# A depthwise and grouped convolution as 128-row products in three column tiles, with shifted copies reloaded through DRAM

## The diff under test

The convolution of every batch becomes 18 products in three column tiles of 32 output channels. A product's 128 rows are 32 channels at four shifts, so that nine taps take three products (taps 0 to 3, 4 to 7, and 8 with zero weights for the other three shifts). The shifted rows are made by DMA: six stores write the padded batch to DRAM, and four loads, one for each shift, bring it back to 32 partitions each. ScalarE issues them one and four steps after the copy of the batch. The weights are replicated on four groups of 32 partitions by 24 small products at the front, and multiplied by the taps on GpSimd. The taps on ScalarE, the additions on GpSimd and the merging on VectorE are gone. In the first layer ScalarE adds the bias into x ahead, and VectorE adds the scaled PSUM result to x in one operation.

```diff
     KW, PAD = 9, 4
-    SPREAD, SPREAD_BATCHES = 6, 5
+    SHIFTS, QUAD = 4, 32
+    TAP_AT = (0, 4, 5)
     SP_ = S + 2 * PAD
...
-        taps = view(at, CH, [KC, SPREAD, S])
-        qpad = view(at + KC * SPREAD * S, CH + 1, [KC, NB, SP_])
-        catt = view(at + KC * SPREAD * S + SW, CH + 1, [KC, TOK])
+        SHIFTED = SP_ - SHIFTS + 1
+        XS = C // QUAD * SP_
+        shifted = [view(at + i * XS, P, [C // QUAD, SP_]) for i in range(2)]
+        qpad = view(at + 2 * XS, CH + 1, [KC, NB, SP_])
+        catt = view(at + 2 * XS + SW, CH + 1, [KC, TOK])
...
         v_rows = dram("v_rows", (NB * SP_, C))
+        x_cols = dram("x_cols", (NB, C * SP_))
...
-        TAPS_AT = 45
+        STORE_COLS, LOAD_COLS = 1, 4
         NORM_AT, TURN_AT = (42, 54, 66, 78, 90, 98, 104), (43, 55, 67, 79, 91, 101)
-        POINT_AT, GATE_AT = (64, 76, 88, 100, 109), (65, 77, 89, 101)
-        PART_AT = (107,)
-        TAP_ADDS = KC * SPREAD // 2 + 2 * KC
+        POINT_AT, GATE_AT = (52, 64, 76, 88, 100, 109), (53, 65, 77, 89, 101)
         LAST_STEP = NB * NH + TAIL
         KERN_AT, MAXIMA_AT, EXPONENTS_AT, WEIGHTS_AT = (85, 103), (86, 105), (87, 106), (89, 108)
         VALUES_AT = (84, 87, 92, 98)
         HALVES_AT = (92, 95, 101, 104)
-        MERGE_AT = (90,)
-        CONV_PARTS = 3
-        CONV_BANK, KERN_BANK, VALUES_BANK, FINAL_BANK = {4: 7, 5: 4, 6: 7, 7: 4}, 0, 1, 6
+        CONV_BANK, KERN_BANK, VALUES_BANK, FINAL_BANK = {5: 7, 6: 4, 7: 7}, 0, 1, 6
...
-        SLIDING = [("stats", 7), ("values", 4), ("part", (5, 1)), ("finish", 0), ("slide", 4), ("part", (5, 2)), ("gate", 4), ("turn", 6),
-                   ("values", 5), ("slide", 5), ("part", (6, 0)), ("second", 2), ("norm", 7), ("gate", 5), ("turn", 7), ("finish", 1),
-                   ("part", (6, 1)), ("slide", 6), ("kernels", 2), ("range", 2), ("part", (6, 2)), ("maxima", 2), ("round", 2), ("slide", 7),
-                   ("exponents", 2), ("values", 6), ("weights", 2), ("second", 3), ("part", (7, 0)), ("range", 1), ("gate", 6), ("finish", 2),
-                   ("part", (7, 1)), ("part", (7, 2)), ("slide", 9), ("slide", 8), ("second", 4), ("values", 7), ("sum", 6), ("gate", 7),
-                   ("kernels", 3), ("final_norm", 0), ("final_norm", 1), ("finish", 3), ("maxima", 3), ("exponents", 3), ("sum", 8),
-                   ("weights", 3), ("final", 0), ("slide", 11), ("final", 1), ("slide", 10), ("second", 5), ("final_norm", 2),
+        SLIDING = [("stats", 7), ("values", 4), ("finish", 0), ("slide", 4), ("turn", 6), ("columns", 6), ("gate", 5), ("values", 5),
+                   ("spread", 6), ("slide", 5), ("second", 2), ("norm", 7), ("turn", 7), ("columns", 7), ("finish", 1), ("point", 6),
+                   ("spread", 7), ("slide", 6), ("kernels", 2), ("gate", 6), ("range", 2), ("maxima", 2), ("round", 2), ("slide", 7),
+                   ("point", 7), ("exponents", 2), ("values", 6), ("weights", 2), ("second", 3), ("gate", 7), ("range", 1), ("finish", 2),
+                   ("kernels", 3), ("slide", 9), ("maxima", 3), ("slide", 8), ("exponents", 3), ("second", 4), ("values", 7), ("sum", 6),
+                   ("weights", 3), ("final_norm", 0), ("final_norm", 1), ("finish", 3), ("sum", 8),
+                   ("final", 0), ("slide", 11), ("final", 1), ("slide", 10), ("second", 5), ("final_norm", 2),
...
-        loads.append((dw_sb[:, :, :], A["L2_attn_dw_w"].rearrange("(k p) a n -> p k (a n)", p=CH)))
+        for n in range(SHIFTS):
+            loads.append((dw_rep[n * QUAD:(n + 1) * QUAD, :, 0:KW - n],
+                          dap("L2_attn_dw_w", n, [[KW, QUAD], [QUAD * KW, C // QUAD], [1, KW - n]])))
...
         for kc in range(KC):
-            prep.append((pw_blk[:, kc, :, :].rearrange("p n d -> p (n d)"), CH, CH, pw_t[:, kc, :]))
...
-        N_PREP = len(prep)
+        N_PREP = len(prep) + 1
+        REP_BANK = 7
...
-            for kc in range(KC):
-                for k in range(SPREAD, KW):
-                    pool.tensor_scalar(merged[:, kc, k - SPREAD, :], pw_t[:, kc, :], dw_sb[:, kc, k:k + 1], None, ALU.mult)
+            pool.wait_ge(prep_ready, N_PREP)
+            for g, k in enumerate(TAP_AT[:2]):
+                step(pool.tensor_tensor(conv_w[:, g, :, :], pw_rep[:, :, :], dw_rep[:, :, k:k + 1].to_broadcast([P, C // QUAD, QUAD]), ALU.mult))
+            step(pool.memset(conv_w[:, 2, :, :], 0.0))
+            last_quad = slice(P - QUAD, P)
+            step(pool.tensor_tensor(conv_w[last_quad, 2, :, :], pw_rep[last_quad, :, :],
+                                    dw_rep[last_quad, :, TAP_AT[2]:TAP_AT[2] + 1].to_broadcast([QUAD, C // QUAD, QUAD]), ALU.mult))
...
-            def add_taps(b):
-                pool.wait_ge(sp_taps, b + 1)
-                half, wide = SPREAD // 2, KC * SPREAD // 2
-                for kc in range(KC):
-                    for n in range(half):
-                        pool.tensor_tensor(taps[:, kc, n, :], taps[:, kc, n, :], taps[:, kc, half + n, :], ALU.add).then_inc(sp_depth, 1)
-                norm_power(b + 2)
-                pool.wait_ge(sp_depth, TAP_ADDS * b + wide)
-                for kc in range(KC):
-                    pool.tensor_tensor(taps[:, kc, 0, :], taps[:, kc, 0, :], taps[:, kc, 1, :], ALU.add).then_inc(sp_depth, 1)
-                pool.wait_ge(sp_depth, TAP_ADDS * b + wide + KC)
-                for kc in range(KC):
-                    pool.tensor_tensor(catt[0:CH, kc, b * S:(b + 1) * S], taps[:, kc, 0, :], taps[:, kc, 2, :], ALU.add).then_inc(sp_depth, 1)
-            for b in range(SPREAD_BATCHES):
-                add_taps(b)
+            for b in range(2, NB - 1):
...
+            for u in range(C // QUAD):
+                kc, t = divmod(u, CH // QUAD)
+                mine = slice(t * QUAD, (t + 1) * QUAD)
+                for n in range(SHIFTS):
+                    last = nc.tensor.matmul(ps[n * QUAD:(n + 1) * QUAD, REP_BANK, u * QUAD:(u + 1) * QUAD],
+                                            pw_blk[:, kc, :, :].rearrange("p n d -> p (n d)")[:, mine], ident[0:CH, mine],
+                                            start=True, stop=True, tile_position=(0, n * QUAD))
+            last.then_inc(front_tr, 1)
...
-                after(pe, sp_ca, min(b - 1, 4))
+                after(pe, sp_ca, min(b, 5))
...
-            def pointwise(b):
+            def convolve(b):
                 pe.wait_ge(sp_ones, 1)
-                pe.wait_ge(sp_depth, TAP_ADDS * (b + 1))
-                if b in CONV_BANK:
+                pe.wait_ge(cols_loaded[b % 2], 16 * SHIFTS * (b // 2 + 1))
+                if b not in CONV_BANK:
+                    pe.wait_ge(att.added, b + 3)
+                    pe.wait_ge(ln2.ut_ready, ln2.first + b + 3)
+                elif CONV_BANK[b] == 4:
+                    pe.wait_ge(att.o_copied, 3 * NB)
+                else:
                     pe.wait_ge(att.mx_ready, NB * NH)
-                else:
-                    pe.wait_ge(att.added, b + 4)
-                    pe.wait_ge(ln2.ut_ready, ln2.first + b + 4)
+                    pe.wait_ge(sp_ca, b - 1)
                 for kc in range(KC):
-                    bank = ps[0:CH, CONV_BANK.get(b, 6), kc * S:(kc + 1) * S]
-                    for k in range(SPREAD, KW):
-                        nc.tensor.matmul(bank, merged[:, kc, k - SPREAD, :], qpad[0:CH, kc, b, k:k + S], start=k == SPREAD, stop=False)
-                    last = nc.tensor.matmul(bank, pw_t[:, kc, :], catt[0:CH, kc, b * S:(b + 1) * S], start=False, stop=True)
+                    for g, at in enumerate(TAP_AT):
+                        for t in range(CH // QUAD):
+                            u = kc * CH // QUAD + t
+                            last = nc.tensor.matmul(ps[t * QUAD:(t + 1) * QUAD, CONV_BANK.get(b, 6), kc * S:(kc + 1) * S], conv_w[:, g, u, :],
+                                                    shifted[b % 2][:, u, at:at + S], start=g == 0, stop=g == len(TAP_AT) - 1,
+                                                    tile_position=(0, t * QUAD))
                 last.then_inc(sp_conv, 1)
-            def convolve(what):
-                b, part = what
-                if part == 0:
-                    pe.wait_ge(sp_merged, 1)
-                    pe.wait_ge(ln2.ut_ready, ln2.first + b + 3)
-                    if b == 5:
-                        pe.wait_ge(att.o_copied, 3 * NB)
-                    else:
-                        pe.wait_ge(sp_ca, b - 1)
-                steps = [(kc, k) for kc in range(KC) for k in range(KW)]
-                each = len(steps) // CONV_PARTS
-                for kc, k in steps[part * each:(part + 1) * each]:
-                    last = nc.tensor.matmul(ps[0:CH, CONV_BANK[b], kc * S:(kc + 1) * S], merged_all[:, kc, k, :],
-                                            qpad[0:CH, kc, b, k:k + S], start=k == 0, stop=k == KW - 1)
-                if part == CONV_PARTS - 1:
-                    last.then_inc(sp_conv, 1)
...
```

(103 more changed lines are left out.)

## What the kernel has to compute

```python
out = jnp.einsum('bchw,oc->bohw', out, zc_w) + zc_b.reshape(1, -1, 1, 1)
return jnp.transpose(out, (0, 2, 3, 1)) * scale
...
x = x + _L0_conv_ref(_gn(x), ...)
```

```python
H, K = (12, 9)
IPG = D // H
PAD = (K - 1) // 2
...
dw = jax.lax.conv_general_dilated(x, dw_w, window_strides=(1,), padding=[(PAD, PAD)], feature_group_count=d, ...)
dwg = dw.reshape(b, H, IPG, l)
pw = jnp.einsum('bhil,hoi->bhol', dwg, pw_w).reshape(b, d, l) + pw_b[None, :, None]
conv_attn = pw.transpose(0, 2, 1) * query
kern = jnp.einsum('blhi,hki->blhk', conv_attn.reshape(b, l, H, IPG), ak_w) + ak_b.reshape(H, K)
w = jax.nn.softmax(kern, axis=-1)
v = query @ pt_w.T + pt_b
out = jnp.einsum('blkhd,blhk->blhd', winh, w).reshape(b, l, d)   # winh: 9 shifted windows of v
```

## Where the time went without the edit

| | |
|---|---|
| median of 3 runs | 542.75 us (541.55 to 549.31) |
| span of the profiled execution, slowest core | 540.6 us |
| TensorE busy | 429.8 us, 80% |
| TensorE weight loads | 312.8 us, 58% |
| VectorE busy | 376.0 us, 70% |
| ScalarE busy | 239.7 us, 44% |
| GpSimd busy | 162.5 us, 30% |
| TensorE on the chain that ended last | 46% |
| VectorE on that chain | 23% |

### Its profile

How to read it: one execution, slowest core, us unless ns; L and a number is a source line. 1 busy time by engine, 2 the same in 40 slices (tenths; PEclk the granted TensorE clock), 3 DMA queues, 4 the chain that set the end, 5 groups by cost and what they waited for, 6 DMA issues and landing times.

```text
span 540.6 us, 7538 instructions; the slowest of 8 cores (530.5 to 540.6 us)
## 1 busy us (share of the span) xinstructions
PE 429.8 (80%) x2545; PEld 312.8 (58%) x2545; DVE 376.0 (70%) x855; ACT 239.7 (44%) x494; POOL 162.5 (30%) x206
## 2 busy tenths in 40 slices
PE   3379899989898898899987879977528473885997
PEld 3243346459675666576775668877513162453896
DVE  4899735756486577867759888979377887873432
ACT  3445541143155356778666113142247690661331
POOL 5110111512024200532551975769411161000100
PEclk9656869788869699999997979999876867767799
DMA  5400004654856624550045358263005300600000
GB/s 131 104 5 1 0 0 129 209 171 144 270 172 207 180 68 129 148 149 3 2 127 148 123 159 285 82 212 133 0 1 160 74 0 5 173 0 2 0 2 16
DMA packets 36146, 52.97 MB, mean 98 GB/s; under 512 B 6374, under 2 KB 32060, under 8 KB 35084
## 3 DMA queue, kind: packets, MB, share of 16 engines
q1 hardware_dynamic: 34108, 48.95, 30.8%
q10 hardware_dynamic: 2000, 3.54, 2.1%
HBM read 37.42 MB, written 12.44 MB: 92 GB/s over the span
## 4 chain that ended last, share of the span: by engine, by line
PE 46%; DVE 23%; SPq 8%; POOL 7%; ACT 6%; issue 5%; DMA 4%; ACTq 0%; DVEq 0%; POOLq 0%
PE ps L1208 6%; PE ps L1283 4%; PE ps L1223 4%; PE ps L1554 3%; SPq L614 3%; PE ps L1544 3%; PE ps L1266 3%; PE ps L1049 2%; DVE arena L2510 2%; PE ps L1148 2%; PE ps L1306 2%; SPq L602 2%; SPq L626 2%; PE ps L1019 2%; PE ps L988 1%
## 5 line engine op out<-in xcount | busy, mean ns | idle before, releaser
L2007 DVE TENSOR_REDUCE nmx<-ps 128x2 f32<-128x512 f32 x96 | 63.3, 679 | 31.5 <-PE ps L988 31.1
L1578 ACT ACTIVATE arena<-ps 128x512 f32<-128x512 f32 x96 | 56.0, 588 | 51.4 <-PE ps L1006 50.8
L988 PE MATMUL ps<-k_slot,q_slot 112*128 112x256 f32 x192 | 46.8, 334 | 3.2 <-ACT arena L1714 1.9
L1006 PE MATMUL ps<-q_slot,k_slot 114*128 114x256 f32 x192 | 45.7, 324 | 3.8 <-DMA q_slot<-nmx_rows 2.9
L988 PEld LDWEIGHTS ps<-k_slot,q_slot 112*128 112x128 f32 x192 | 33.4, 213 | 12.2 <-issue 4.7
L888 POOL TENSOR_TENSOR arena<-arena 96x256 f32<-96x256 f32 x30 | 22.7, 790 | 54.1 <-ACT arena L1759 54.1
L1208 PE MATMUL ps<-arena,wqkv 96*96 96x512 f32 x64 | 37.1, 739 | 2.1 <-ACT arena L1649 2.1
L1006 PEld LDWEIGHTS ps<-q_slot,k_slot 114*128 114x128 f32 x192 | 32.4, 208 | 9.7 <-ACT arena L1578 4.8
L2371 DVE TENSOR_TENSOR arena<-arena 128x1728 f32<-128x1728 f32 x16 | 34.1, 2151 | 0.0
L1019 PE MATMUL ps<-arena 128*17 128x256 f32 x384 | 27.1, 402 | 0.0
L1759 ACT ACTIVATE arena<-arena,dw_sb 96x256 f32<-96x256 f32 x60 | 26.6, 498 | 0.3 <-POOL arena L895 0.3
(11 more groups left out here) (356 smaller groups left out, 1049.2 us busy)
## 6 DMA issues: line engine op xcount, KB each, us to landing
arena<-v_rows SPq DMA_DIRECT2D x16, 864.0 KB, 6.2
q_slot<-scr_q_top SPq DMA_DIRECT2D x12, 192.0 KB, 4.4
k_slot<-scr_k_top SPq DMA_DIRECT2D x12, 192.0 KB, 3.7
arena<-in_L_ffn_w_dram SPq DMA_DIRECT2D x1, 2304.0 KB, 13.1
q_slot<-arena SPq DMA_DIRECT2D x18, 96.0 KB, 2.7
res<-in_x_dram SPq DMA_DIRECT2D x4, 384.0 KB, 6.7
v_rows<-arena SPq DMA_DIRECT2D x8, 192.0 KB, 2.0
arena<-in_L_ffn_w_dram SPq DMA_DIRECT2D x1, 1536.0 KB, 8.2
```

Of the source, the lines that this page charges most:

```text
L988: last = nc.tensor.matmul(ps[:, SCORE_BANKS[j % 3], st * S:(st + 1) * S], q[0:-2, st * P:(st + 1) * P], k[0:-2, :], start=True, stop=True)
L1006: last = nc.tensor.matmul(ps[:, 2 + i % 2, tt * S:(tt + 1) * S], k[:, tt * P:(tt + 1) * P], q[:, :], start=True, stop=True)
L1578: nc.scalar.activation(probs[:, i % 8, :], ps[:, 2 + i % 2, :], ACT.Exp).then_inc(a.p_ready, 1)
L2007: vec.tensor_reduce(mine, ps[:, SCORE_BANKS[j % 3], :].rearrange("p (t s) -> p t s", s=S), AX, ALU.max, negate=True).then_inc(a.mx_ready, 1)
```

## On the chip

The kernel now needs 7.8% more time.

The changed kernel took 584.43 us in the median (581.91 to 589.06, 4 runs) against 542.27 us before. The ratio is 1.0784, with a 95% interval of 1.0733 to 1.0834, so it is slower by 42 us. In the profiled execution the slowest core had a span of 580.1 us (before: 540.6 us).

The account below looks back on a forecast made before the run. The prediction took TensorE to pace attention and the sliding windows, with VectorE and GpSimd right behind it in the latter. It summed 542.75 - 7 - 3.3 - 2.3 - 0.8 + 6 = 535.3 us, range 525 to 546.

Parts of the forecast that it names:

- 3.0 us per batch for the tiled products: Convolution: six rounds of three column-tiled products at 0.5 us a round, in place of 18 direct products in 7.78 us.
- the gains of the other parts: Merging of taps on VectorE -3.3 us, five pointwise batches within attention -2.3 us, one ScalarE step in channel mixing -0.8 us.
- the cost of the round trip: Six stores and four loads per batch issued by ScalarE: 1 us lost in each of six batches, +6 us.
- the prediction's case for a slower kernel: Issues strictly one behind another stall exponents 3 us per batch; the DRAM round trip holds TensorE in the sliding stage: about 552 us.
- The two stages of the saving: Attention up to about 302 us, paced by TensorE; then sliding windows, where VectorE and GpSimd wait right behind TensorE.
- half of TensorE's saving, -7 us: Behind attention: three tiled convolutions save TensorE 14 us, but VectorE's work leaves room for about half, -7 us.
- 2.3 us of TensorE's: Within attention: five pointwise batches go from 3.5 us to about 3.0 us each, -2.3 us.
- VectorE's merging of taps: Merging stands on the chain, ten in 1.87 us, eighteen in 3.3 us; its removal saves 3.3 us.
- One step less in the channel mixing, -0.8 us: Channel mixing: it loses one ScalarE step, saving 0.8 us.

## Looking back

### Why the prediction was wrong

The prediction was 535 us, in a range of 525 to 546, by a sum of -7.4 us; measured were 584.43 us, 42 us above the kernel before. The main cause is the round trip of each batch through DRAM, six stores and four loads, for which two in-order engines wait. Without it, with the same 18 tiled products taking their rows from the batch on chip (which leaves the shifts out, so that the values are not the reference's), the kernel took 531.8 us, against 540.7 us before in that round. Put back in steps, it cost 14.7 us for the issues and the traffic with neither engine waiting (546.5 us), 18.7 us more for ScalarE's wait for the stores (565.3 us), and 19.2 us more for TensorE's wait for the loads (584.4 us). The two last shares depend on the order: TensorE's wait put back first cost 28.2 us (574.8 us), and ScalarE's then 9.7 us.

- **What was to be saved was there in good part, where the round trip was absent.** The forecast was 3.0 us per batch for the tiled products and, with the gains of the other parts, 13.4 us. The products took 2.72 us where they did not stall, and the kernel without the round trip was 8.9 us faster than before, two thirds of the forecast. Attention and the stage behind it together took 11.8 us less. In the changed kernel none of this arrives. The Trainium skill, in "TensorE: Matmul & The Clock Gate", section "Packing small matmuls", gives a measured 2.38x for three column tiles of 32 columns of weights at 512 columns. Here 18 fp32 products of 256 columns went from 7.78 to 2.72 us, 2.86x, and the measurement decides.

- **The step that failed: the cost of the round trip was sized by its issues alone, +6 us.** The sum had nothing for the time until the transfers land. Stalls of TensorE on them stood only in the prediction's case for a slower kernel, there for the stage behind attention alone, and at 552 us even that was 32 us too low. What the runs showed in its place: TensorE was idle for 35.9 us right before its products, 15.8 us of it within attention. There the products stand four heads behind the loads, and TensorE reached them 4.6 us after the first load had been issued. In the first stall the loads landed after 8.5 us, with the 16 DMA engines busy for 94% of the time with them and the loads of the next batches; where those did not compete, the same loads landed after 3.9 us, and the stall was 1.2 us or none. TensorE stood for 7.3 us, twice. That the place was too early, under this load of the DMA engines, is shown by the products moved twelve heads later: 584.4 to 565.5 us with the same transfers, and attention back from 161.6 to 144.6 us (2.8 us of it are one batch's products, which that move puts behind attention). The Trainium skill says in "DMA: Bandwidth & Descriptors", section "Issuing engines are not separate DMA queues", that transfers run on the same 16 DMA engines whichever engine issued them, and interleave. The trace agrees: 65.4% and 28.2% of these engines' time for the two queues in that window.

- **Missing from the sum: the wait for the stores inside ScalarE's list.** The load of a batch may be issued only when its stores have landed, and ScalarE does this wait itself. Everything behind it in its list is held up: copies that free a bank, values, weights. In the kernel in which only ScalarE waits, the stores' landing behind attention, beside the window loads, stood on the chain three times (7.07, 6.89, 7.94 us). With the same transfers but without this wait, the stage behind attention shrank from 128.6 to 114.6 us. Behind attention ScalarE's wait alone explains the loss that the two waits make there: once ScalarE waits, TensorE's wait adds nothing (128.6 and 128.8 us). TensorE's wait alone makes about half of it (121.3 us). In the changed kernel's longest stall both can be seen in a row: of TensorE's 14.88 us the first 4.7 us passed until the stores had landed and ScalarE could issue the loads.

- **The issues themselves were expected at 1 us of lost time in each of six batches.** Six stores in a row were expected to hold ScalarE for 3.6 us; they span 2.71 us, four loads 2.47 us. With neither engine waiting for these transfers, TensorE stood 7.4 us in five waits behind exponents (before: 0.6 us), close to the 6 us. But issues and traffic together cost 14.7 us. How the other half divides between the traffic (8.1 MB more) and the issues isn't told apart by a run.

- **Lost on top: the clock.** Behind the stalls of 7.30, 7.34, 5.19 and 14.88 us the same products took 4.42, 5.34, 4.12 and 5.36 us in place of 2.8, at a granted clock of 0.62, 0.50, 0.67 and 0.50, of which 0.50 is the lower level of 1.2 GHz. That is 8 us in all; over the whole core the mean granted clock fell from 0.842 to 0.815.

- **The two stages of the saving**: they can't be judged in the changed kernel, only without the round trip. Behind attention half of TensorE's saving, -7 us, was forecast; that stage took 104.3 us in place of 109.9, 5.6 us less (4.1 us in the median of the eight cores). Within attention the forecast was -5.6 us, 2.3 us of TensorE's and 3.3 us for VectorE's merging of taps, which ran from 284.0 to 287.3 us before, ahead of the last scores at 290.2 us; that stage took 133.7 us in place of 139.9, 6.2 us less (8.1 us in the median of the eight cores). No run separates the merging from the taps that ScalarE and GpSimd no longer do there.

- **One step less in the channel mixing, -0.8 us**: this had the wrong sign. Alone it made the kernel 0.4% slower (542.0 us, interval 1.0007 to 1.0071).

### What to carry to other kernels

A detour through DRAM between two neighbouring steps is priced by its two landings under the load that the DMA engines already carry at that moment, and not by its issues alone; look at the DMA share of exactly that stretch, and place the consumer by the slowest landing. In its rules for kernel authors the Trainium skill ("DMA: Bandwidth & Descriptors", section "Rules for kernel authors") says to issue a DMA early and wait on its semaphore late. The trace agrees: with the products placed twelve heads later the stalls within attention were gone, and the kernel took 19 us less. And an engine that has work of its own in an ordered list shouldn't be the one to wait for a store before it issues a load: that wait was worth 18.7 us here, though ScalarE was busy for only 37% of the changed kernel's span. Whether another engine could do this wait and the issues at less cost, no run shows.

### What the runs showed of the hardware that was not expected

- A store of 33 KB from 32 partitions landed in 1.8 us in the median, but in up to 8.1 us with window loads of 864 KB in flight (352 to 360 us); a load of 197.6 KB took 2.8 to 10.2 us.
- The same four loads of 197.6 KB landed after 3.9 us with the DMA engines busy for 51 to 58% of the time, and after 8.5 us with them busy for 94%.
- One issue on ScalarE's queue let the next exponent start 0.14 us behind it, as before, but six in a row held it for 2.8 us: short spacing behind a single issue doesn't carry over to a row of them.
- Three column tiles of fp32 products with 128 rows and 32 columns of weights ran 18 products of 256 columns in 2.76 us, and in 2.72 us with 96 rows. The number of rows made no difference that counts.
